# The last layer with inputs held in the array and the weight column moved, and a store of 16 bytes per partition

### What does this kernel compute?

```python
h = jnp.concatenate([z, dense_ctx], axis=1)      # 512 x 1040
h = jnp.maximum(h @ W_top1 + b_top1, 0.0)        # 512 x 512
h = jnp.maximum(h @ W_top2 + b_top2, 0.0)        # 512 x 256
y = h @ W_top3                                   # 512 x 1
return y
```

### What was edited?

The last layer swaps the roles of its operands. `top_out` is held as weights, 128x128 at a time, and the weight column of 128x1 is moved; the result of one matmul is a column on 128 partitions. There are four such blocks (`bt`) for each of the two feature halves (`m`), eight matmuls in place of two. Block `bt` takes every fourth example, so that partition `p` ends with the four examples 4p to 4p+3. TensorE waits for each half by a semaphore of its own: the half that ScalarE writes first, the half that VectorE writes second. ScalarE evicts 128x4 numbers, and the store writes 16 bytes from each of 128 partitions.

```diff
-        y_row = fld[0:1, 3, M2, :]
+        y_cols = fld[:, 3, M2, 0:BT]
...
-            sp.dma_start(out.rearrange("b o -> o b"), y_row).then_inc(stored, 16)
+            sp.dma_start(out.rearrange("(p t) o -> p (t o)", p=P), y_cols).then_inc(stored, 16)
...
             for m in range(M2):
-                pe.wait_ge(top2_out, M2)
-                last = pe.matmul(mm[0:1, 1, 0, :], bias[:, C_W3 + m:C_W3 + m + 1], top_out[:, m, :],
-                                 start=m == 0, stop=m == M2 - 1)
+                pe.wait_ge(top_dve if m else top_act, 1)
+                for bt in range(BT):
+                    last = pe.matmul(mm[:, 1, bt, 0:1], top_out[:, m, :].rearrange("p (c t) -> p t c", t=BT)[:, bt, :],
+                                     bias[:, C_W3 + m:C_W3 + m + 1], start=m == 0, stop=m == M2 - 1,
+                                     skip_group_check=True)
             last.then_inc(y_done, 1)
...
-            act.activation(top_out[:, 0, :], mm[:, 0, 0, :], ACT.Relu, bias=bias[:, C_T2:C_T2 + 1]).then_inc(top2_out, 1)
+            act.activation(top_out[:, 0, :], mm[:, 0, 0, :], ACT.Relu, bias=bias[:, C_T2:C_T2 + 1]).then_inc(top_act, 1)
             act.wait_ge(y_done, 1)
-            act.activation(y_row, mm[0:1, 1, 0, :], ACT.Copy).then_inc(y_ready, 1)
+            act.activation(y_cols, mm[:, 1, :, 0], ACT.Copy).then_inc(y_ready, 1)
...
             dve.tensor_scalar(top_out[:, 1, :], mm[:, 0, 1, :], bias[:, C_T2 + 1:C_T2 + 2], 0.0, ALU.add,
-                              ALU.max).then_inc(top2_out, 1)
+                              ALU.max).then_inc(top_dve, 1)
```

More of the change, by code:

```diff
@@ L270, in logic_tower @@
         top2_done = sem("top2_done")
-        top2_out = sem("top2_out")
+        top_act = sem("top_act")
+        top_dve = sem("top_dve")
         y_done = sem("y_done")
```

### What did one profiled run look like?

One profiled execution on the slowest core, in us unless ns is written; L12 is line 12 of the kernel. 1 busy time (PEld: TensorE's weight loads), 2 busy tenths in 40 slices (PEclk: granted clock), 3 DMA queues, 4 the chain that ended last, 5 costly groups with the idle time before them and its releaser, 6 DMA issues.

```text
span 540.4 us, 6047 instructions
## 1 busy us (share of the span) xinstructions
PE 527.5 (98%) x2354; PEld 435.7 (81%) x2354; DVE 388.4 (72%) x364; ACT 233.5 (43%) x252; POOL 244.0 (45%) x191
## 2 busy tenths in 40 slices
PE   7699999999999999999999999999999999899997
PEld 6588888888888888888888888888888888788885
DVE  5475888786778798755968887868783892974742
ACT  2354756654548444525364354232324523222422
POOL 5228708248425887572544867354551830000000
PEclk9799999999999999999999999999999999999999
DMA  7967957569485868865544545878876688332200
GB/s 238 363 111 137 212 180 186 145 114 192 129 282 178 188 151 156 158 140 102 156 156 130 163 152 200 281 263 303 300 268 199 243 285 228 117 118 78 80 0 0
DMA packets 37983, 95.62 MB, mean 177 GB/s; under 512 B 4470, under 2 KB 5110, under 8 KB 37954
## 3 DMA queue, kind: packets, MB, share of 16 engines
q0 software_dynamic: 20416, 54.74, 39.9%
q1 hardware_dynamic: 17250, 40.40, 21.8%
q10 hardware_dynamic: 288, 0.09, 0.1%
HBM read 93.12 MB, written 2.10 MB: 176 GB/s over the span
## 4 chain that ended last, share of the span: by engine, by line
PE 86%; DMA 6%; DVE 4%; issue 1%; ACT 1%; POOL 1%; SPq 0%; POOLq 0%; DVEq 0%; ACTq 0%
PE mm L480 29%; PE mm L482 28%; PE mm L481 28%; DMA fld<-rem_dram 3%; DMA fld<-table,field_rows_i 1%; DMA rem_dram<-fld 1%; DMA w_ring<-Wn 1%; DVE fld L973 1%; PE mm L491 1%; DVE w_lo L808 0%; DVE fld L986 0%; ACT w_hi L645 0%; PE mm L625 0%; POOL fld L470 0%; DVE x_lo L997 0%
## 5 line engine op out<-in xcount | busy, mean ns | idle before, releaser
L480 PE MATMUL mm<-x_hi,w_hi 128*128 128x512 f32 x744 | 291.0, 391 | 5.5 <-DVE x_lo L819 3.7
L481 PE MATMUL mm<-x_lo,w_hi 128*128 128x512 f32 x744 | 290.4, 390 | 0.0
L482 PE MATMUL mm<-x_hi,w_lo 128*128 128x512 f32 x744 | 290.4, 390 | 0.0
L480 PEld LDWEIGHTS mm<-x_hi,w_hi 128*128 128x128 f32 x744 | 140.3, 189 | 35.6 <-issue 6.7
L401 POOL DMA_INDIRECT nat<-table,quarter_rows x96 | 137.5, 1432 | 60.6 <-DVE fld L867 32.9
L482 PEld LDWEIGHTS mm<-x_hi,w_lo 128*128 128x128 f32 x744 | 140.2, 188 | 29.5
L481 PEld LDWEIGHTS mm<-x_lo,w_hi 128*128 128x128 f32 x744 | 140.2, 189 | 29.0
L645 ACT ACTIVATE w_hi<-w_ring 128x1024 fp32r<-128x1024 f32 x69 | 73.2, 1062 | 185.2 <-PE mm L482 179.6
L808 DVE TENSOR_TENSOR w_lo<-w_ring,w_hi 128x1024 fp32r<-128x1024 f32 x69 | 84.0, 1217 | 66.1 <-ACT w_hi L645 66.0
L401 POOL DMA_INDIRECT fld<-table,field_rows_i x32 | 45.9, 1435 | 48.8 <-DVE fld L973 34.8
L867 DVE STREAM_TRANSPOSE fld<-nat 128x1024 f32<-128x1024 f32 x24 | 51.8, 2156 | 2.3 <-DMA nat<-table,quarter_rows 2.3
(11 more groups left out here) (111 smaller groups left out, 287.1 us busy)
## 6 DMA issues: line engine op xcount, KB each, us to landing
w_ring<-Wa SPq DMA_DIRECT2D x24, 512.0 KB, 4.3
w_ring<-Wo SPq DMA_DIRECT2D x24, 512.0 KB, 4.5
w_ring<-Wn SPq DMA_DIRECT2D x16, 512.0 KB, 4.6
w_sum<-Wn POOLq DMA_DIRECT2D x12, 512.0 KB, 5.8
w_sum<-Wa POOLq DMA_DIRECT2D x12, 512.0 KB, 6.1
w_ring<-Wt SPq DMA_DIRECT2D x5, 512.0 KB, 3.2
w_sum<-Wn SPq DMA_DIRECT2D x4, 512.0 KB, 7.8
w_ring<-Wn POOLq DMA_DIRECT2D x4, 512.0 KB, 8.7
```

The source lines that it names most:

```text
L480: pe.matmul(bank, wh, xh, start=first, stop=False, skip_group_check=True)
L481: pe.matmul(bank, wh, xl, start=False, stop=False, skip_group_check=True)
L482: return pe.matmul(bank, wl, xh, start=False, stop=last, skip_group_check=True)
```

### How fast was the old version?

| | us |
|---|---|
| median of three runs | 542.66 |
| lowest, highest | 540.74, 544.42 |
| the profiled execution's own time | 542.23 |
| its span in the trace | 540.4 |
| PE busy (share of the span) | 527.5 (98%) |
| DVE busy | 388.4 (72%) |
| ACT busy | 233.5 (43%) |
| start of the last store's issue | 538.83 |

### Faster or slower?

The edit hardly moved the run time (+0.50%).

The changed kernel takes 545.87 us (median of 11 runs, 544.90 to 547.47), the kernel before 543.80 us (11 runs, 540.74 to 545.46). The ratio is 1.0050, with a 95% interval of 1.0034 to 1.0067: it is slower by half a per cent, some 2 to 3.5 us.

What follows compares the result with a forecast made beforehand. TensorE was taken to bound the kernel for 98% of its span, but the change to touch only the single chain in the last 5 us. Terms -0.35 - 0.4 + 0.5 = -0.25 us gave 542.4 us, range 540.6 to 544.6.

Steps and rivals of the forecast that it cites:

- ScalarE's copy: Eviction after the last layer: four columns in place of 512 take an estimated 0.2 us against 0.59, saving 0.4.
- What bounds the stretch: Last 5 us of the kernel: VectorE's eviction, last layer, its eviction and store form one chain, where everything counts in full.
- The head start of the first half: Last layer's first half no longer waits for VectorE: it starts when ScalarE ends, about 535.5, and is done at 536.7.
- The layer at 1.16 us a half: Last layer: each half costs about 1.16 us, priced from four fp32 transposes; it ends about 0.35 us before the old end.
- The store at +0.5 us: Final store: 16 bytes from each of 128 partitions, priced at the setup integers' 2.1 us against 1.57, adds about 0.5.

### Why was the prediction wrong?

The prediction was no change, 542.4 us in a range of 540.6 to 544.6, from a sum of -0.25 us: the last layer -0.35, ScalarE's copy -0.4, the store +0.5. The time rose by half a per cent, to 545.87 us, and the trace puts 2.22 us on the changed stretch. The main cause is two costs at the very end of the chain, which two smaller gains do not cover. The last layer holds blocks whose columns lie 16 bytes apart, and loading them takes twice the time: 3.89 us, against 1.95 us with neighbouring columns held and all else as changed. And the store of 16-byte pieces takes 2.93 us from its issue to the end of the span, against 1.57 for 2 KB from one partition.

About 1.1 us of the distance from 542.4 to 545.87 is not the change: the forecast started from 542.66 us, the median of three runs, and eleven runs of the kernel before gave 543.80. From there the forecast sum gives 543.55, and the measured +2.22 gives 546.02.

- **What bounds the stretch: right.** The prediction said that the eviction, the last layer, its eviction and the store form one chain in which everything counts in full. The four terms of that chain add up to the whole 2.22 us. With only the layer changed, the stretch from VectorE's eviction to the end grew by 0.88 us, with only the store changed by 1.60 (in a trace whose store ended 0.24 us later than in the kernel with both).
- **The head start of the first half: right.** The last layer begins 0.06 us after VectorE's eviction starts, where it began 0.81 us after it: 0.75 us saved.
- **The layer at 1.16 us a half: the step that failed first.** It measured 1.95 us a half. The price came from early fp32 transposes whose held columns lie eight numbers apart (four in the last layer), taken for four operations in eight records. They were eight operations, one record each, while a matmul leaves two; by luck the number of records, eight a half, was right. The price of a record was not. A transpose takes 0.12 to 0.13 us per record with held columns four or eight numbers apart; a matmul, at the same full clock, takes 0.23 to 0.235 at either distance, and 0.11 to 0.12 at distance one or two. So the layer ended 1.27 us later than before (-0.75 + 2.02) in place of 0.35 us earlier: a miss of 1.6 us. On the mechanism, the Trainium skill, "Advanced Engine Details and Errata", section Memory Cachelines, says that SBUF, the on-chip memory in which these blocks lie, has lines of 16 bytes and that at least two accesses to a line are needed to absorb the memory's latency. Four-byte columns at distance 1 and 2 meet a line four times and twice, at 4 and 8 once, and the measured step of matmuls, from 0.12 to 0.23 us, lies just between 2 and 4. The lines themselves no run shows, and why transposes escape the cost stays open: the section does not say.
- **ScalarE's copy: right.** 0.17 us measured where 0.2 was estimated.
- **The store at +0.5 us: the second step that failed.** That it would cost more was right; what was priced, and how, was not. It cost +1.36 us in the changed kernel, 0.86 more than forecast. About half of this is a comparison of unlike times: 2.1 us from issue to landing, of a load of 192 bytes to each of 128 partitions, was set against 1.57 us from issue to the end of the span. In the seven traces of this study that show both ends of such a store, the span ends about 0.4 us after the landing (0.37 to 0.46), so that load, taken to the end, would have given about +0.95, an estimate from these numbers (2.1 + 0.4 - 1.57). The other half is the landing itself: the store writes 16 bytes from each partition and landed after 2.5 us in the changed kernel, 2.5 to 2.8 in all six traces that had it. The same 128 pieces with 512 bytes each landed in 1.5 us, so the size of the pieces had to be priced more than their number. Most of the cost is silence behind the last packet: 1.85 us with 16-byte pieces, 0.80 with pieces of 512 bytes, 0.70 with 2 KB in one piece. The Trainium skill, "DMA: Bandwidth & Descriptors", section Specifications, gives 512 bytes as the least transfer for full rate and says that below it the DMA does read-modify-write. These times agree with a cost of that kind, but no run here shows the read itself.

The two mis-sized terms, 1.62 us in the layer and 0.86 in the store, make up the distance from -0.25 to +2.22. The device times of the two halves taken alone do not separate them from no change (the ratios were 1.0012, 0.9994 to 1.0029, for the store and 1.0022, 0.9999 to 1.0044, for the layer); the split rests on the traces, where each stretch repeated closely: 2.93 to 3.17 us from issue to end in six traces with 16-byte stores, 1.57 and 1.59 in two with the old one.

### What carries over to other kernels?

Swapping the held and the moved operand of a matmul made the load of the held block the pace here, so ask first how its columns lie: here columns 16 bytes apart took 1.94 us more than neighbouring ones over eight fp32 matmuls. Take the price of a load from rows of the same operation; transposes of equally spaced blocks showed half of it. At the end of a kernel a store is paid until it has landed and the span has ended, so compare like with like: issue to landing, or issue to the end. Here 2 KB in pieces of 16 bytes landed in 2.5 us, 64 KB in pieces of 512 in 1.5.

### What was not expected of the hardware?

- A transpose and a matmul in fp32 with blocks equally spaced differ by about a factor of two in a load: 0.12 against 0.23 us per record at distance 4, both at the full clock.
- The slow load does not follow TensorE's clock. At a granted clock of 0.5 (1.2 GHz) the records lay 0.23 us apart at distance 4 and 0.24 at distance 8; at 1.0 (2.4 GHz) it was 0.23 and 0.235. In the kernel that stored pieces of 512 bytes the clock fell to 0.5 within the last layer, which still took 3.89 us. Transposes did slow with it: 0.12 to 0.13 us per record at 1.0, 0.21 to 0.22 at 0.5.
- Moving 128 columns in place of one cost 0.11 us over eight matmuls with strided blocks, since the load hides it.
- 128 pieces of 16 bytes pass in 0.3 us and are followed by 1.85 us in which no DMA engine moves anything before the span ends; behind 2 KB in one piece it was 0.70 us.
